# Five changes of operand order, loads and statistics in an eight-core attention and feed-forward kernel

### Which function is being tuned?

```python
xn = layernorm(x)
normed = layernorm(xn) * ln_g + ln_b
v, gate = split(silu(normed @ W_hidden + b_hidden))       # 2048 wide each
qk = silu(normed @ W_qk + b_qk)                           # 2048 wide
q, k = qk * os_gamma[0] + os_beta[0], qk * os_gamma[1] + os_beta[1]
attn = softmax(einsum('bid,biD->bdD', q, k) / 2048)
s = (v * sum(attn, -1) * gate) @ W_out + b_out + xn
y = xn
for l in range(2):
    h = shift_token(y)             # the upper 512 columns come from the row before
    q, k, v = split(h @ wqkv[l]); q, k = rotary(l2norm(q), l2norm(k))
    y = y + local_attention(q, k, v) @ wo[l]              # windows of 512, 8 heads of 64
    h = layernorm(shift_token(y)) * ln_g[l] + ln_b[l]
    a, g = split(h @ w1[l] + b1[l])                       # 2730 wide each
    y = y + (a * gelu(g)) @ w2[l] + b2[l]
out = x + s * silu(y)
```

### What was edited?

- First projection: `wqkv` is loaded in column parts (v, q, k) in batches, behind the first two tiles of x, and `W_qk` behind it; ACT evicts the shifted operand HT of the next tile at the end of a tile's turn, ahead of the next AT, where it came after AT.
- Similarity: DVE makes the rank-one terms of rows 0, 8 and 15 itself, POOL the other 13; before, DVE made that of row 0.
- Output product: SyncE loads x in three buffers, POOL no longer issues these loads.
- Norm 1: each half row's statistics are taken right after its `wo` addition in attention 1, into two tiles; the upper half's statistics (6 numbers a row) are shifted one row down by DMA, and joined in groups of four tiles. Odd tiles' transposes are evicted by DVE, and the first four rows stand between the last four `wo` tiles.
- Feed-forward 1 works in groups of 7, 7 and 8 (layer 0 keeps 8, 7, 7), and the output stage has seven buffers, three of them filled after the norm.

```diff
-GROUPS = ((0, 8), (8, 15), (15, 22))
+GROUPS = (((0, 8), (8, 15), (15, 22)), ((0, 7), (7, 14), (14, 22)))
 EPS = 1e-5
+STAT_STEPS = (31, 47, 63)
 SUM_STEPS = (7, 8, 10, 11, 12)
+Z_DVE = (0, 8, 15)
+Z_POOL = tuple(d for d in range(16) if d not in Z_DVE)
...
-        self.XR = at("XR", [128, 512], F32, 188)
+        self.XR = at("XR", [128, 3, 512], F32, 88)
...
-        self.FS = at("FS", [128, 3, D], F32, 128)
-        self.FX = at("FX", [128, 3, D], F32, 140)
+        pos = (160, 168, 176, 128, 136, 144, 152)
+        self.FS = [at(f"FS{i}", [128, D], F32, p) for i, p in enumerate(pos)]
+        self.FX = [at(f"FX{i}", [128, D], F32, p + 4) for i, p in enumerate(pos)]
...
-        for k in range(DT):
-            pool.dma_start(out=self.WQKV[0][:, k, :], in_=h["wqkv"][0][k * 128:(k + 1) * 128, :]
-                           ).then_inc(sem["wqkv_in"], 16)
+        for t in range(2):
+            pool.wait_ge(sem[f"x_in{t}"], 16)
+        for n, (p, k) in enumerate((p, k) for p in (2, 0, 1) for k in range(DT)):
+            batch = n // 4
+            part = sem["wqkv_a" if batch % 2 == 0 else "wqkv_b"]
+            if n % 4 == 0 and batch >= 2:
+                pool.wait_ge(part, 64 * (batch // 2))
+            pool.dma_start(out=self.WQKV[0][:, k, p * 512:(p + 1) * 512],
+                           in_=h["wqkv"][0][k * 128:(k + 1) * 128, p * 512:(p + 1) * 512]
+                           ).then_inc(part, 16)
...
+            if T == 0:
+                pe.wait_ge(sem["wqkv_a"], 64 * (1 + (2, 0, 1).index(p)))
+                pe.wait_ge(sem["wqkv_b"], 64 * (1 + (2, 0, 1).index(p)))
...
                 ev.then_inc(sem["at_ev"], 1)
-                self.act_shift_ev(act, 0, t)
             if t >= lag:
                 self.act_silu(act, 0, t - lag)
             if 0 <= t < NT:
                 self.act_qkv_ev(act, 0, t)
             if 0 <= t + 2 < NT:
                 self.act_cast(act, 0, t + 2)
+            if 0 <= t + 1 < NT:
+                self.act_shift_ev(act, 0, t + 1)
...
+        self.dve_half_stats(dve, t, c)
+
+    def dve_half_stats(self, dve, t, c):
+        sem = self.sem
+        dve.wait_ge(sem["r_add"], 32 + 2 * t + c + 1)
+        if c == 0:
+            dve.bn_stats(self.LST1[:, t, 0:6], self.R[:, t, 0:512]).then_inc(sem["st_half"], 1)
+        else:
+            dve.bn_stats(self.S2U[:, t, :], self.R[:, t, 512:1024]).then_inc(sem["st_hi"], 1)
+
+    def sp_stat_shift(self, sp, c):
+
+        sem, t0 = self.sem, 4 * c
+        sp.wait_ge(sem["st_hi"], t0 + 4)
+        if c >= 1:
+            sp.wait_ge(sem["st_sh"], 48 * c)
+        for lo, hi in ((0, 112), (112, 127)):
+            sp.dma_start(out=self.LST1[lo + 1:hi + 1, t0:t0 + 4, 6:12],
+                         in_=self.S2U[lo:hi, t0:t0 + 4, :]).then_inc(sem["st_sh"], 16)
+        a = max(t0, 1)
+        sp.dma_start(out=self.LST1[0:1, a:t0 + 4, 6:12], in_=self.S2U[127:128, a - 1:t0 + 3, :]
+                     ).then_inc(sem["st_sh"], 16)
+
+    def dve_stats1(self, dve, c):
+        sem, ch = self.sem, self.sem["dve_chain"]
+        dve.wait_ge(sem["st_half"], 4 * c + 4)
+        dve.wait_ge(sem["st_sh"], 48 * (c + 1))
+        if c == 0:
+            dve.wait_ge(sem["st_zero"], 2)
+        for t in range(4 * c, 4 * c + 4):
+            dve.bn_aggr(self.LMV1[:, t, :], self.LST1[:, t, :]).then_inc(ch, 1)
+            self.dc += 1
+        dve.wait_ge(ch, self.dc)
+        dve.tensor_scalar(self.LVE1[:, 4 * c:4 * c + 4], self.LMV1[:, 4 * c:4 * c + 4, 1], EPS,
+                          None, op0=ALU.add).then_inc(sem["lmv"], 1)
...
+            if q in (16, 22, 30):
+                self.sp_stat_shift(sp, (16, 22, 30).index(q))
...
+            if l == 1 and j - 1 in STAT_STEPS:
+                self.act_lrs(act, 4 + STAT_STEPS.index(j - 1))
...
+                if j in STAT_STEPS:
+                    self.dve_stats1(dve, STAT_STEPS.index(j))
...
-        if d == 0:
-            dve.scalar_tensor_tensor(self.TR[:, 0, :], self.C[:], self.bet0[:, 0:1],
-                                     self.TR[:, 0, :], op0=ALU.mult, op1=ALU.add
+        if d in Z_DVE:
+            dve.scalar_tensor_tensor(self.TR[:, b, :], self.C[:], self.bet0[:, d:d + 1],
+                                     self.TR[:, b, :], op0=ALU.mult, op1=ALU.add
                                      ).then_inc(sem["dve_chain"], 1)
             self.dc += 1
             dve.wait_ge(sem["dve_chain"], self.dc)
-            dve.scalar_tensor_tensor(self.TR[:, 0, :], self.B1V[:], self.gs[:, 0:1],
-                                     self.TR[:, 0, :], op0=ALU.mult, op1=ALU.add
+            dve.scalar_tensor_tensor(self.TR[:, b, :], self.B1V[:], self.gs[:, d:d + 1],
+                                     self.TR[:, b, :], op0=ALU.mult, op1=ALU.add
                                      ).then_inc(sem["t_add"], 1)
         else:
-            dve.wait_ge(sem["z_done"], 4 * d)
+            dve.wait_ge(sem["z_done"], 4 * (Z_POOL.index(d) + 1))
...
-        for d in range(1, 16):
-            if d >= 2:
-                pool.wait_ge(sem["t_add"], d)
+        for n, d in enumerate(Z_POOL):
+            if n >= 1:
+                pool.wait_ge(sem["t_add"], Z_POOL[n - 1] + 1)
...
+        if q == 0:
+            sp.wait_ge(sem["qkv_mm"], 96)
+        if q >= 3:
+            sp.wait_ge(sem["xbs"], q - 2)
+        sp.dma_start(out=self.XR[:, q % 3, :],
+                     in_=h["x"][t * 128:(t + 1) * 128, c * 512:(c + 1) * 512]
+                     ).then_inc(sem[f"xr_in{q % 3}"], 16)
...
-            else:
-                pool.wait_ge(ch, self.pc)
-            pool.dma_start(out=self.XR[:], in_=h["x"][t * 128:(t + 1) * 128, cs]
-                           ).then_inc(sem["xr_in"], 16)
-            pool.wait_ge(sem["xr_in"], 16 * (q + 1))
+            pool.wait_ge(sem[f"xr_in{q % 3}"], 16 * (q // 3 + 1))
...
-        for t in range(12, NT):
+        self.pe_wo(pe, 1, 12, (6, 7))
+        for t in range(13, NT):
             self.pe_wo(pe, 1, t, (6, 7))
-        for t in range(4):
-            self.pe_ln1_t(pe, t)
-        for c in range(1, 4):
-            self.pe_ln1_t(pe, 4 * c)
+            self.pe_ln1_t(pe, t - 13)
+        self.pe_ln1_t(pe, 3)
+        for c in range(1, 5):
+            if c < 4:
+                self.pe_ln1_t(pe, 4 * c)
             for m in range(3):
-                self.pe_ln1_t(pe, 4 * c + 1 + m)
+                if c < 4:
+                    self.pe_ln1_t(pe, 4 * c + 1 + m)
                 if m == 0:
-                    pe.wait_ge(sem["nt_ev"], 16 + 4 * c)
+                    pe.wait_ge(sem["nt_ev"], 16 + 2 * c)
+                    pe.wait_ge(sem["nt_ev2"], 2 * c)
                 self.pe_w1_unit(pe, 1, 3 * (c - 1) + m)
...
-        for c in range(5):
-            if c < 4:
-                self.act_lrs(act, 4 + c)
-                for t in range(4 * c, 4 * c + 4):
-                    self.act_ln1_ev(act, t)
-            if c >= 1:
+        for t in range(NT):
+            if t % 2 == 0:
+                self.act_ln1_ev(act, t)
+            if t == 5:
+                self.act_lrs(act, 7)
+            if t >= 7 and t % 4 == 3:
                 for m in range(3):
-                    self.act_gelu(act, 1, 3 * (c - 1) + m)
-
-    def dve_stats1(self, dve, c):
-        sem, ch = self.sem, self.sem["dve_chain"]
-        for t in range(4 * c, 4 * c + 4):
-            T = 16 + t
-            dve.wait_ge(sem["r_add"], 2 * T + 2)
-            dve.bn_stats(self.LST[:, 0:6], self.R[:, t, 0:512]).then_inc(ch, 1)
-            dve.wait_ge(sem[f"rsh{T % 3}"], self.rsh_val[T])
-            dve.bn_stats(self.LST[:, 6:12], self.RSH[1][t % 8][:]).then_inc(ch, 1)
-            self.dc += 2
-            dve.wait_ge(ch, self.dc)
-            dve.bn_aggr(self.LMV1[:, t, :], self.LST[:]).then_inc(ch, 1)
-            self.dc += 1
-            dve.wait_ge(ch, self.dc)
-        dve.tensor_scalar(self.LVE1[:, 4 * c:4 * c + 4], self.LMV1[:, 4 * c:4 * c + 4, 1], EPS,
-                          None, op0=ALU.add).then_inc(sem["lmv"], 1)
-
-    def dve_rows1(self, dve, c):
-        sem = self.sem
-        dve.wait_ge(sem["lrs"], 4 + c + 1)
-        for t in range(4 * c, 4 * c + 4):
-            T = 16 + t
-            if t >= 2:
-                dve.wait_ge(sem["lt_tp"], T - 1)
-            mu, rs = self.LMV1[:, t, 0:1], self.LRS1[:, t:t + 1]
-            dve.tensor_scalar(self.XB[1][:, t % 2, 0:512], self.R[:, t, 0:512], mu, rs,
-                              op0=ALU.subtract, op1=ALU.mult).then_inc(sem["xb_lo"], 1)
-            dve.wait_ge(sem["xb_lo"], T + 1)
-            dve.tensor_scalar(self.XB[1][:, t % 2, 512:1024], self.RSH[1][t % 8][:], mu, rs,
-                              op0=ALU.subtract, op1=ALU.mult).then_inc(sem["xb_done"], 1)
+                    self.act_gelu(act, 1, 3 * (t // 4 - 1) + m)
+        for m in range(3):
+            self.act_gelu(act, 1, 9 + m)
+
+    def dve_row1(self, dve, t):
+        sem, T = self.sem, 16 + t
+        dve.wait_ge(sem["lrs"], 4 + t // 4 + 1)
```

(128 more changed lines are left out.)

8 lines of the change are left out of this document (2 added, 6 removed).

### Where does the old version spend its time?

One profiled execution on the slowest core, in us unless ns is written; L12 is line 12 of the kernel. 1 busy time (PEld: TensorE's weight loads), 2 busy tenths in 40 slices (PEclk: granted clock), 3 DMA queues, 4 the chain that ended last, 5 costly groups with the idle time before them and its releaser, 6 DMA issues.

```text
span 2654.5 us, 36425 instructions; the slowest of 8 cores (2620.8 to 2654.5 us)
## 1 busy us (share of the span) xinstructions
PE 2265.4 (85%) x11832; PEld 1035.2 (39%) x11832; DVE 1204.9 (45%) x2036; ACT 985.1 (37%) x1840; POOL 803.8 (30%) x640
## 2 busy tenths in 40 slices
PE   1778788899995879999999997787998459999996
PEld 0333334344442334434444443333444224444442
DVE  3776303777763660012323235834666642323337
ACT  2555435456542574311010104434566352011122
POOL 2011231677774266411002004045632231000000
PEclk9888799899997889999999998998899579999999
DMA  7211321000014634254432202066333205132229
GB/s 152 68 48 44 66 68 33 1 1 1 1 33 99 161 79 84 56 84 57 77 40 38 32 2 59 17 161 138 96 91 86 63 2 78 17 52 32 44 73 324
DMA packets 188233, 176.54 MB, mean 67 GB/s; under 512 B 77746, under 2 KB 147730, under 8 KB 187794
## 3 DMA queue, kind: packets, MB, share of 16 engines
q0 software_dynamic: 84624, 78.79, 18.8%
q1 hardware_dynamic: 103426, 95.41, 12.1%
HBM read 193.05 MB, written 29.36 MB: 84 GB/s over the span
## 4 chain that ended last, share of the span: by engine, by line
PE 63%; DVE 10%; ACT 8%; DMA 7%; issue 6%; POOL 4%; SPq 1%; DVEq 0%; ACTq 0%; POOLq 0%
PE PS L1519 23%; PE PS L1538 10%; PE PS L1362 7%; PE PS L535 5%; PE PS L944 3%; PE PS L576 3%; DMA XR<-x 3%; PE PS L895 2%; PE PS L931 2%; PE PS L1640 2%; POOL XBS L1737 2%; ACT AT L593 2%; PE PS L976 1%; DMA FX<-x 1%; PE PS L1325 1%
## 5 line engine op out<-in xcount | busy, mean ns | idle before, releaser
L1519 PE MATMUL PS<-NTF,W1s 128*128 128x512 bf16 x2816 | 624.9, 385 | 23.5 <-ACT GE L1562 15.5
L1577 DVE SCALAR_TENSOR_TENSOR PROD<-PS,b1a,GE 128x512 bf16<-128x512 f32 x176 | 131.9, 751 | 644.9 <-PE PS L1519 473.3
L1519 PEld LDWEIGHTS PS<-NTF,W1s 128*128 128x128 bf16 x2816 | 278.6, 99 | 365.7 <-issue 44.5
L1562 ACT ACTIVATE GE<-PS,b1g 128x512 bf16<-128x512 f32 x176 | 120.9, 689 | 684.7 <-PE PS L1519 684.7
L1029 ACT ACTIVATE PTG<-PS 128x640 bf16<-128x640 bf16 (+4 forms) x256 | 164.4, 642 | 251.4 <-PE PS L931 251.3
L1362 PE MATMUL PS<-A,WH 128*128 128x512 bf16 x1024 | 232.6, 388 | 29.0 <-DMA WH<-whag 24.7
L944 PE MATMUL PS<-QK 128*128 128x512 bf16 x1024 | 244.9, 385 | 0.9 <-ACT QK L634 0.9
L1085 DVE TENSOR_REDUCE NM<-PS 128x1 f32<-128x640 f32 (+4 forms) x256 | 178.5, 734 | 136.8 <-PE PS L900 135.8
L1538 PE MATMUL PS<-W2a,PROD 128*128 128x512 bf16 x768 | 198.1, 381 | 16.4 <-DVE R L1604 16.4
L1038 ACT ACTIVATE PB<-PS,NM 128x640 bf16<-128x640 f32 (+4 forms) x256 | 184.2, 730 | 46.7 <-DVE NM L1085 46.5
L1604 DVE TENSOR_TENSOR R<-R,PS 128x512 f32<-128x512 f32 x192 | 130.8, 687 | 148.0 <-PE PS L1538 148.0
(11 more groups left out here) (164 smaller groups left out, 3088.5 us busy)
## 6 DMA issues: line engine op xcount, KB each, us to landing
W1s<-w1ag POOLq DMA_DIRECT2D x44, 512.0 KB, 5.9
VGT<-vg_scr SPq DMA_DIRECT2D x32, 512.0 KB, 5.0
XT<-x SPq DMA_DIRECT2D x16, 512.0 KB, 4.1
WH<-whag POOLq DMA_DIRECT2D x16, 512.0 KB, 7.8
R<-x SPq DMA_DIRECT2D x16, 512.0 KB, 4.3
vg_scr<-VG POOLq DMA_DIRECT2D x16, 512.0 KB, 3.2
XR<-x POOLq DMA_DIRECT2D x32, 256.0 KB, 3.4
s_scr<-SO SPq DMA_DIRECT2D x32, 256.0 KB, 2.9
```

The source lines that it names most:

```text
L1519: mm = pe.matmul(self.bank(b), self.W1[m % 3][:, k, side * 128:(side + 1) * 128], self.NTF[:, k, c * 512:(c + 1) * 512], start=(k == 0), s ...
L1577: dve.scalar_tensor_tensor(self.PROD[:, m - m0, c * 512:(c + 1) * 512], self.bank(2 * self.pair[l][i] + 1), self.b1a[:, KH * l + m:KH * l ...
```

### How fast was the old version?

| what | value |
|---|---|
| three runs, median | 2653.27 us (2648.29 to 2682.8) |
| the profiled execution | 2656.05 us, span of its slowest core 2654.5 us |
| busy, of the span | PE 85%, DVE 45%, ACT 37%, POOL 30% |
| 132 to 200 us (first projection) | PE busy 54.02 of 68.00 us, clock 0.80 |
| 400 to 600 and 600 to 840 us (attention 0) | PE busy 180.76 of 200.00 and 200.19 of 240.00 us |
| 1800 to 1900 us (attention 1) | PE busy 77.43 of 100.00 us, clock 0.85 |
| 2080 to 2300 us (norm 1, then products) | PE busy 157.62 of 220.00 us, clock 0.82 |
| 2580 to 2655 us (output) | PE busy 47.56 of 75.00 us, DMA share 0.96, 328 GB/s |

### What happened to the run time?

New time over old: 0.9475, so faster.

The changed kernel takes 0.9475 of the time of the kernel before (95% interval 0.9444 to 0.9506): 2507.8 us against 2648.3 us. Some executions of a program on 8 cores are disturbed (the cores of a die run at a lower clock and take longer), so the times and ratios here are of undisturbed ones alone; the median of all four executions was 2526.19 us.

The account below looks back on a forecast made before the run. TensorE was taken as busy 85% of the span, the change acting where it is not. Six gains sum to 158 us, so 2653 becomes 2495, put at 2505 us for the next limits; range 2460 to 2560 us.

Parts of the forecast that it names:

- The order in the projection: First projection: with HT evicted ahead of AT, most of TensorE's 3.50 us wait a tile goes, 38 us in all.
- The loads in parts: Start of the first projection: loads in parts start the first product some 8 us earlier.
- The two rank-one rows: Attention 0: GpSimd in turn with VectorE paces the additions, 23.54 us apart; two rows fewer count for 25 us.
- The loads of x: Attention 1: GpSimd waits 88.9 us for 28 loads of x; loads ahead remove it, 28 us gained.
- Norm 1: Last wo tiles to feed-forward products, 140 us: statistics inside the attention and evictions on two engines take 42 us off.
- The end: End, DMA share 0.96: 3 of 24 MB moved ahead, and products ending earlier for them, give 17 us.
- The way to the other side: VectorE becomes the pace of both attentions and the projection, end stays transfer-bound: about 2615 us; within 2% given 0.06.

### Why was the prediction right, and which of its terms were off?

The forecast was 2505 us, a sum of six gains of 158 us with 10 us taken back; the kernel took 2507.8 us (2526.19 us as the median of all four executions), inside the range of 2460 to 2560. The direction was right, and so was the mechanism of most terms. That the total came so close is luck in part: one term failed (25 us forecast, 14 measured), two were mis-sized (8 and 17 us, 42 and about 32 us), and their errors cancel in part.

The main cause of the measured outcome is that three waits of one engine for another, each in its own stage, left the chain that ends last. In the first projection ScalarE evicts the shifted operand of the products ahead of the other operand, AT, where it stood behind: with the order alone undone the kernel took 2541.0 us against 2507.8 us, 33 us more. In attention 1 the loads of x leave GpSimd's chain: undone alone, 2542.3 us, 35 us. The statistics of layer 1's norm are taken in the attention: undone alone, 2543.7 us, 36 us. The weight loads of the projection (17 us) and the two rank-one rows given to VectorE (14 us) follow, and the five undone parts add to 135 us; the kernel gained 140 us. Taken as ratios to the kernel before, timed beside each, the five are 29, 30, 29, 16 and 10 us, 114 us in all. The end buffers, the groups of feed-forward 1 and the evictions on two engines were not undone alone. By the traces the end gained 18 us; with it the parts add to 153 us one way and 132 us the other, on either side of the gain, so how far they are independent is open.

- **The order in the projection (38 us forecast): right, measured 33 us.** TensorE's wait for the shifted operand fell from 58.4 to 3.3 us. That less came than that wait has its reason in the next limit, VectorE's chain, which the forecast named: in the trace after, a tile's turn on the chain is VectorE's rotation and norm operations for about half of its time, with TensorE's transposes and ScalarE's root between them, 15.7 us a tile (91.63 to 232.86 us in nine turns) where it was 17.1 us. What was not in the forecast is that the products themselves became quicker, 8.06 to 5.35 us for the 24 of a tile: the granted clock of the projection went from 0.82 to 0.91, so it was at the upper of its two levels (1.2 and 2.4 GHz) for more of the stretch, in which TensorE no longer stands still ahead of each tile's products. What of the 33 us is the clock's is open.
- **The loads in parts (8 us forecast): mis-sized, measured 17 us.** The forecast had the first product 8 us earlier; it came 28 us earlier, at 25.1 instead of 53.4 us. Before, it had waited for the whole of `wqkv`, with the transfers of x and `W_qk` beside it; now it waits for a third of it. With whole rows loaded at the start again it came at 53.3 us, but the products then took 221.0 us instead of 233.9 us: of the 28 us 13 are caught up by the end of the projection.
- **The two rank-one rows (25 us forecast): the step failed, measured 14 us.** The forecast read the spacing of 23.54 us between the additions of the rank-one term in attention 0 as the pace of GpSimd in turn with VectorE. It is the pace of four attention steps: with two rows taken off GpSimd the spacing stayed at 23.53 us, and VectorE had waited for GpSimd's term only 3 times, 18.7 us in all, in the kernel before. What the change could give was in the tail behind the last attention steps, where the rows stand 20.6 us apart because of GpSimd; the last row, made by VectorE, now takes 8.9 us.
- **The loads of x (28 us forecast): right, measured 28 us in the attention (348.6 to 320.2 us) and 35 us in the whole kernel when undone alone.** VectorE had waited for GpSimd's half tile 14 times, 60.9 us in all; after the change that wait is gone, and with the loads put back it is 66.0 us.
- **Norm 1 (42 us forecast): mis-sized, about 32 us** (the time from the attention's end to the last product with W1, the first weight matrix of feed-forward 1, fell by 39 us, 6.9 of them work moved behind it). The mechanism was right: the first of these products came 18 us sooner, and with the statistics alone put back it came as late as before the change (49.3 against 48.7 us after the attention). The forecast put 32 operations into the attention; 24 lie there and 8 between the last wo tiles. What took away from the gain is a new wait that the forecast did not have: the preload of the end buffers (3 MB) starts when the norm ends, just when W2 (1.75 MB) and the next W1 tile are loaded, and TensorE waits a median of 10.2 us for that tile where it waited at most 1.6 us. With the preload put off alone, the median wait is 3.5 us and the kernel 6 us faster, 2501.6 us. The fourth W1 tile has little slack at this point by the order of the work: its buffer is free only when the tenth of the first twelve units (one weight tile by 512 rows each) is done, and W2 is issued when the norm's last transpose is. Before the change 14.9 us lay between the two issues, and after it 8.2 us, as the norm's units now follow each other sooner.
- **The end (17 us forecast): right, 18 us by the traces** (from the last W1 product 80.7 to 69.4 us, with 6.9 us more products in it). It was not undone alone, so how it divides between the seven buffers and the preload is open.

The way to the other side, VectorE as the new pace of both attentions, did not come: with the statistics in it attention 1 took 320.2 us, and without them 321.6 us, and in attention 0 the rows stayed 23.53 us apart, but for one 26.22 us behind the row that VectorE made.

The preload's 3 MB and the W1 tiles were in two queues, that of SyncE and that of GpSimd, and the tiles were slower for it: the three W1 loads issued from 2059 to 2067 us took a median of 18.7 us with the preload beside them and 11.0 us without. The Trainium skill (DMA: Bandwidth & Descriptors, "Queues, rings and completion order") states that each transfer engine takes turns between the queues that have work for it, packet by packet; by that rule another queue is no way round a full set of engines. The trace agrees in so far as the DMA share is about 9 tenths through the 20 us in question and the load in the other queue is slower; the taking of turns itself is seen in no run here. With the preload later, the W1 load issued beside it at 2101.0 us took 14.4 us, the one before it and the one behind it 5.6 us each, and TensorE waited for none of the three.

### What carries over to other kernels?

An equal spacing in the chain doesn't say who paces it: look at how often the consumer waited for the producer, and how often the reverse. Here the consumer had waited 3 times, 18.7 us in all, and the producer 14 times, 72.9 us in all; that told it before the change, and a term of 25 us was really 14. A preload that starts at the first moment its buffer is free can start just when the next stage fetches its own weights; try a later trigger, where that stage runs on what it has. Statistics of a row that is complete by halves can be taken in the stage that makes it, as long as that engine has slack there; the statistics then wait for a shift of 6 numbers a row and not for one of 512.

### What did the runs show of the hardware that was not expected?

In the projection VectorE's small operations are long when one of GpSimd falls on them. Timeline of the changed kernel, VectorE first, then GpSimd in the same stretch:

```profile
169.81 0.42 DVE L789 TENSOR_TENSOR T1a<-QN,TAB 128x512 bf16<-128x512 bf16 x1
170.14 2.42 DVE L793 TENSOR_TENSOR T2a<-QN,TAB 128x256 bf16<-128x256 bf16 x2
172.48 0.41 DVE L789 TENSOR_TENSOR T1a<-QN,TAB 128x512 bf16<-128x512 bf16 x1
172.82 0.48 DVE L793 TENSOR_TENSOR T2a<-QN,TAB 128x256 bf16<-128x256 bf16 x2
```

```profile
169.89 2.31 POOL L508 TENSOR_TENSOR QSUM<-QSUM,QK 128x1024 f32<-128x1024 f32 x1 [13.37 <-ACT QK L655]
```

Two operations that take 0.48 us together took 2.42 us; they began 0.25 us behind GpSimd's addition, and ended 0.36 us behind its end, about the time of one of them alone (0.28 us). The chain of waits shows a VectorE operation of 1.8 to 2.3 us in each of ten turns of the projection, where the median one takes 0.42 us or less; in layer 1's projection, which has no such addition of GpSimd, none takes over 0.83 us. The Trainium skill (SBUF — State Buffer, "Who interferes with whom") states that a VectorE instruction with two inputs in SBUF contends with a GpSimd instruction that reads SBUF, and that the later one blocks until the first is done; the trace agrees, by the rows above. About 1.7 us a tile, 27 us over 16 tiles, is the most that could be won if GpSimd's additions fell elsewhere. That is an estimate from these rows, not tried.
